# A transformer block on one core: the last attention group divided in its own rows, new item tables and a reordered prologue

**Profiler page.** How to read it: one execution, slowest core, us unless ns; L and a number is a source line. 1 busy time by engine, 2 the same in 40 slices (tenths; PEclk the granted TensorE clock), 3 DMA queues, 4 the chain that set the end, 5 groups by cost and what they waited for, 6 DMA issues and landing times.

```text
span 859.4 us, 12346 instructions
## 1 busy us (share of the span) xinstructions
PE 736.0 (86%) x4348; PEld 275.9 (32%) x4348; DVE 507.4 (59%) x1250; ACT 563.3 (66%) x584; POOL 159.4 (19%) x163
## 2 busy tenths in 40 slices
PE   1769797989997999999999999999899899955564
PEld 1332222333233333343333233433232223313232
DVE  6653824575513677868636887685046753704995
ACT  0216564867984677698876786897868889850331
POOL 5040030025101214071111140300102043002110
PEclk9989898999999999999999999999999899996655
DMA  3047087163846072726672635248556171011001
GB/s 105 12 126 110 8 262 126 23 105 120 154 126 108 2 113 60 112 55 158 136 147 64 98 74 81 47 114 147 124 110 99 26 143 31 15 36 52 1 0 50
DMA packets 31217, 74.75 MB, mean 87 GB/s; under 512 B 12452, under 2 KB 14116, under 8 KB 30636
## 3 DMA queue, kind: packets, MB, share of 16 engines
q1 hardware_dynamic: 26988, 64.43, 37.7%
q0 software_dynamic: 3072, 8.39, 3.5%
q10 hardware_dynamic: 1088, 1.05, 0.4%
HBM read 47.63 MB, written 21.76 MB: 81 GB/s over the span
## 4 chain that ended last, share of the span: by engine, by line
PE 52%; DVE 15%; ACT 12%; DMA 9%; issue 5%; SPq 4%; POOL 2%; DVEq 0%; ACTq 0%; POOLq 0%
PE o_ps L580 18%; PE s_ps L639 13%; ACT probs L715 8%; PE m_ps L489 5%; PE m_ps L536 4%; DMA sums<-o_sb 3%; DMA hid<-in_L_ffn_W 3%; DVE hid L1297 3%; PE m_ps L566 2%; PE m_ps L498 2%; DMA inv_dram<-sums 2%; PE m_ps L551 2%; PE m_ps L559 2%; ACT hid L701 1%; DMA parts_dram<-work 1%
## 5 line engine op out<-in xcount | busy, mean ns | idle before, releaser
L715 ACT ACTIVATE probs<-s_ps 128x1024 f32<-128x1024 f32 x512 | 491.7, 1023 | 165.4 <-PE s_ps L639 164.3
L580 PE MATMUL o_ps<-probs,vs 128*32 128x512 f32 x2048 | 277.6, 615 | 0.6 <-ACT probs L715 0.6
L639 PE MATMUL s_ps<-qh,kh 64*128 64x512 f32 x1024 | 215.4, 475 | 14.4 <-ACT probs L715 12.5
L639 PEld LDWEIGHTS s_ps<-qh,kh 64*128 64x128 f32 x1024 | 87.1, 188 | 183.2 <-ACT probs L715 146.9
L489 PE MATMUL m_ps<-xT,wqkv 128*128 128x512 f32 x128 | 70.9, 662 | 2.5 <-ACT xT L680 1.4
L580 PEld LDWEIGHTS o_ps<-probs,vs 128*32 128x32 f32 x2048 | 40.6, 108 | 82.7 <-issue 81.1
L1297 DVE SCALAR_TENSOR_TENSOR hid<-m_ps,sx,b_row 128x512 f32<-128x512 f32 x64 | 45.2, 745 | 17.6 <-PE m_ps L551 16.7
L946 POOL TENSOR_TENSOR h<-h,b_row 128x256 f32<-128x256 f32 x32 | 23.3, 729 | 168.3 <-DVE xq L1257 165.9
L536 PE MATMUL m_ps<-wp,attn 128*128 128x256 f32 x128 | 36.8, 431 | 19.9 <-POOL attn L962 19.9
L1118 DVE TENSOR_SCALAR qk<-m_ps,bqk 128x512 f32<-128x512 f32 x30 | 22.3, 747 | 45.5 <-PE m_ps L489 45.5
L953 POOL COPY vs<-vn 128x512 f32<-128x512 f32 x16 | 9.9, 621 | 198.3 <-PE o_ps L580 133.8
(11 more groups left out here) (147 smaller groups left out, 698.9 us busy)
## 6 DMA issues: line engine op xcount, KB each, us to landing
parts_dram<-work SPq DMA_DIRECT2D x32, 512.0 KB
qh<-parts_dram SPq DMA_DIRECT2D x90, 128.0 KB
kh<-parts_dram SPq DMA_DIRECT2D x30, 256.0 KB
attn<-o_sb SPq DMA_DIRECT2D x64, 64.0 KB, 2.4
a_div<-inv_dram SPq DMA_DIRECT2D x64, 64.0 KB
out_h<-h SPq DMA_DIRECT2D x4, 1024.0 KB, 8.1
kh<-parts_dram SPq DMA_DIRECT2D x30, 128.0 KB
kh<-parts_dram SPq DMA_DIRECT2D x30, 112.0 KB
```

Source lines behind the costliest of these rows:

```text
L580: last = nc.tensor.matmul(o_ps[32 * hh:32 * hh + 32, og % 2, :], vs[og // HALVES % 2][:, j, hh, :], probs[:, s % 2, hh, :], start=(j == 0) ...
L639: last = nc.tensor.matmul(s_ps[:, n % 2, a, :], kh[g % 2][r, p, j * P:(j + 1) * P], qh[g % 2][r, p, half * HALF:(half + 1) * HALF], start= ...
L715: nc.scalar.activation(probs[:, s % 2, 2 * p:2 * p + 2, :], s_ps[:, n % 2, :, :], ACT.Exp).then_inc(exp_done, 1)
```

**Timings so far.**

| | before |
|---|---|
| time, median of 3 runs (lowest to highest) | 863.4 us (861.02 to 863.54) |
| the profiled execution's own time / its span | 861.15 us / 859.4 us |
| mean granted TensorE clock | 0.932 |
| busy: TensorE / VectorE / ScalarE / GpSimd | 736.0 / 507.4 / 563.3 / 159.4 us |
| exponentials (L715) | 512, 491.7 us in sum |
| stretch of the score slots | from about 62 to about 765 us |

**Task.**

```python
h = jnp.take(projection, idx, axis=0)                       # 4 x 1024 x 256
x = layernorm(h)
q, k, v = split_heads(x @ W_qkv + b_qkv)                    # 16 heads of 16
q_row_2 = max over rows of (sum over columns of |q|) ** 2   # one number per head
k_col_2 = max over columns of (sum over rows of |k|) ** 2   # one number per head
sim = -(q_row_2 - 2 * (q @ k.T) + k_col_2) / (fro(q) * inf(x.T))
h = h + concat_heads(softmax(sim) @ v) @ W_proj + b_proj
y = layernorm(h)
h = h + bitlinear(gelu(bitlinear(y, W1, b1)), W2, b2)       # ternary W, rows rounded to 8 bits
```

**Patch.** The last group of the last sequence is no longer moved and divided through DRAM: the sums are inverted in place (divide_last), a matmul with a picking matrix spreads them over the 32 rows of each head, VectorE multiplies o_sb by them, and the projection takes these rows by a third product with the matching rows of W_proj (wp_last). The last sequence's rows are stored in four transfers of two tiles. The tables FULL and FIRST assign the items to other slots; the load of the feed-forward weights goes from slot 13 to slot 20, its first use from 22 to 37, and the transposes of FULL from slots 3 to 6 to slots 0 to 3. In the prologue the statistics come ahead of the splits, and the queries are placed ahead of the fold, two of the four into o_ps; only the addition of the column that the fold makes follows it.

```diff
 FULL = {
-    3: [("xT", 0)], 4: [("xT", 1)], 5: [("xT", 2)], 6: [("xT", 3)], 7: [("proj", 0)], 8: [("proj", 1)],
-    9: [("proj", 2), ("proj", 3), ("store", 0)], 10: [("proj", 4), ("proj", 5), ("proj", 6)],
-    11: [("proj", 7), ("rstd", 0)], 12: [("ka", 0)], 13: [("xq", 0), ("k", 0)], 14: [("xq", 1), ("k", 1)],
-    15: [("xqT", 0), ("xqT", 1)], 16: [("xsum", 0), ("xq", 2), ("qa", 0), ("xq", 3)], 17: [("q", 0)],
...
-    59: [("gT", 7), ("split", ("q", 1))], 60: [("down", 7)], 61: [("stats", 1)], 63: [("norm", 1)],
+    0: [("xT", 0)], 1: [("xT", 1)], 2: [("xT", 2)], 3: [("xT", 3)], 4: [("qa", 0), ("q", 0)], 5: [("ka", 0)],
+    6: [("k", 0)], 7: [("proj", 0)], 8: [("proj", 1)], 9: [("proj", 2), ("proj", 3), ("store", 0)],
+    10: [("xsum", 0), ("proj", 4), ("proj", 5)], 11: [("proj", 6)], 12: [("proj", 7)],
+    13: [("rstd", 0), ("load", 0), ("qa", 1)], 14: [("xq", 0), ("q", 1), ("xq", 1)],
...
+    57: [("down", 5), ("gq", 7)], 58: [("down", 6), ("stats", 1)], 59: [("va", 3)], 60: [("v", 3)],
+    61: [("gT", 7)], 62: [("norm", 1), ("down", 7)],
 }
...
 FIRST = {
...
-    0: [("c.qa", 2)], 1: [("c.q", 2)], 2: [("c.qa", 3)], 3: [("c.q", 3), ("c.sq", 1)],
...
-    12: [("c.split", ("q", 1))], 13: [("wload", 0), ("ka", 0)], 14: [("k", 0)], 16: [("qa", 0), ("q", 0)],
...
-    22: [("wabs", 0), ("q", 2)], 23: [("qa", 3), ("absq", 0)], 24: [("q", 3), ("wsum", 0)],
...
+    20: [("wload", 0), ("qa", 3)], 21: [("q", 3), ("absq", 0)], 22: [("qrow", 0)], 23: [("ka", 0)],
...
+    37: [("wabs", 0), ("ka", 3)], 38: [("k", 3)], 39: [("stat", 0)], 40: [("va", 1), ("fold", 0)],
...
+    55: [("split", ("q", 1)), ("wT", 3)], 58: [("stats", 1)], 59: [("norm", 1)],
...
     55: [("gT", 6)], 56: [("down", 6)], 57: [("gT", 7)], 58: [("down", 7)], 60: [("base", 0)],
+    63: [("last_inv", 0)],
 }
...
 PRE_ITEMS = table(("head_stats", 0, 0), ("head_norm", 0, 0), ("xT", 0, 0), ("xT", 2, 0), ("head_stats", 1, 0),
                   ("head_norm", 1, 0), ("k", 0, 0), ("q", 0, 0), ("xT", 1, 0), ("xT", 3, 0), ("xsum", 0, 0),
                   ("k", 1, 0), ("q", 1, 0), ("v", 0, 1), ("sq", 0, 1), ("absq", 0, 1), ("fro", 0, 1),
-                  ("split", ("k", 0), 1), *[("place", ("k", p, j), 1) for j in range(2) for p in range(2)],
-                  ("sk", 0, 1), ("v", 1, 1), ("qrow", 0, 1), ("v", 2, 1), ("scale", 0, 1), ("diag", 0, 1),
-                  ("v", 3, 1), ("stat", 0, 1), ("split", ("q", 0), 1), ("gather", 0, 1), ("fold", 0, 2),
-                  *[("place", ("q", p, j), 2) for j in range(2) for p in range(2)])
-
-TAIL_ITEMS = table(*[("proj", t, 0) for t in range(NT)], ("rstd", 0, 0),
+                  ("sk", 0, 1), ("qrow", 0, 1), ("scale", 0, 1), ("diag", 0, 1), ("v", 1, 1),
+                  ("split", ("k", 0), 1), ("stat", 0, 1), *[("place", ("k", p, j), 1) for j in range(2) for p in range(2)],
+                  ("split", ("q", 0), 1), ("v", 2, 1), ("v", 3, 1),
+                  *[("place", ("q", 1, j), 2) for j in range(2)], *[("place", ("q", 0, j), 2) for j in range(2)],
+                  ("fold", 0, 2), ("placed", 0, 2), ("placed", 1, 2), ("gather", 0, 2))
+
+TAIL_ITEMS = table(("last_bc", 0, 0), ("last_div", 0, 0), ("last_inv", 1, 0), ("proj", 0, 0), ("proj", 1, 0),
+                   ("last_bc", 1, 0), ("last_div", 1, 0), *[("proj", t, 0) for t in range(2, NT)], ("rstd", 0, 0),
                    *[(name, range(t, t + 1) if name == "gelu" else t, n + 2)
                      for n in range(-1, NT + 2)
-                     for name, t in (("xq", n + 1), ("turn", n - 2), ("up", n), ("gelu", n),
-                                     ("xqT", n + 1), ("gq", n - 1), ("down", n - 2)) if 0 <= t < NT],
-                   ("store", 0, 0), ("store", 1, SLOTS - 1))
+                     for name, t in (("xq", n + 1), ("turn", n - 2), ("up", n), ("gelu", n), ("xqT", n + 1),
+                                     ("gq", n - 1), ("down", n - 2), ("rows", n - 2)) if 0 <= t < NT],
+                   ("store", 0, 0))
...
-            if name in UNITS_OF:
+            if name in UNITS_OF and (name != "place" or arg[0:2] != ("q", 1)):
...
+        wp_last = sb("wp_last", [P, D])
+        sum_pick = sb("sum_pick", [P, P])
...
         grow = sb("grow", [P, N])
+        last_inv = grow
...
+            def place_pair(arg, bank):
+
+                which, p, j = arg
+                w = 0 if which == "k" else 1
+                pe.wait_ge(setup_step, FILLS)
+                pe.wait_ge(part_ready, w + 1)
+                for c in range(2):
+                    last = nc.tensor.matmul(bank, place[:, w, c, p * P:(p + 1) * P].bitcast(F32R),
+                                            rings[w][c][:, j * HALF:(j + 1) * HALF].bitcast(F32R),
+                                            start=(c == 0), stop=(c == 1))
+                return last
...
+                if it[0] == "last_bc":
+                    half = it[1]
+                    pe.wait_ge(last_ready, half + 1)
+                    pe.wait_ge(exp_done, B * SLOTS * PAIRS)
+                    nc.tensor.matmul(s_ps[:, 1, half, :], sum_pick[:], last_inv[:, half * HALF:(half + 1) * HALF],
+                                     start=True, stop=True).then_inc(last_full, 1)
...
+                if arg == ("q", 1, 0) or arg == ("q", 1, 1):
+                    place_pair(arg, o_ps[:, arg[2], :]).then_inc(o_placed, 1)
+                    return
...
                 elif name == "proj":
                     pe.wait_ge(o_norm, (beta + 1) * DT)
-                    for k in range(DT):
-                        last = nc.tensor.matmul(bank[:, 0:D], attn[:, k, arg * P:(arg + 1) * P],
-                                                wp[:, k, :], start=(k == 0), stop=(k == DT - 1))
+                    here = slice(arg * P, (arg + 1) * P)
+                    if b < B:
+                        for k in range(DT):
+                            last = nc.tensor.matmul(bank[:, 0:D], attn[:, k, here], wp[:, k, :],
+                                                    start=(k == 0), stop=(k == DT - 1))
+                    else:
+
+                        pe.wait_ge(last_done, arg * HALVES // NT + 1)
+                        pe.wait_ge(wp_last_in, 16 * GH)
+                        nc.tensor.matmul(bank[:, 0:D], attn[:, 0, here], wp[:, 0, :], start=True, stop=False)
+                        nc.tensor.matmul(bank[:, 0:D], attn[0:GH * HD, 1, here], wp[0:GH * HD, 1, :],
+                                         start=False, stop=False)
+                        last = nc.tensor.matmul(bank[:, 0:D], o_sb[:, here], wp_last[:], start=False, stop=True)
                     last.then_inc(unit_full, 1)
...
-                    for p in range(PAIRS):
-                        freed(pe, ROUNDS[-1][1][("place", ("q", p, half))])
+                    freed(pe, ROUNDS[-1][1][("place", ("q", 0, half))])
+                    pe.wait_ge(q_placed, half + 1)
...
-                elif name == "place" and arg[0:2] != ("q", 0):
+                elif name == "place" and arg[0] == "k":
                     which, p, j = arg
-                    dst = (kh if which == "k" else qh)[0]
-                    if which == "q":
-                        act.wait_ge(q_col_ready, 1)
                     act.wait_ge(setup_step, FILLS)
                     act.wait_ge(unit_full, u + 1)
-                    nc.scalar.activation(dst[:, p, j * HALF:(j + 1) * HALF], m_ps[:, u % 2, :], ACT.Identity,
-                                         bias=k_col[:] if which == "k" else q_col[:, p:p + 1])\
-                        .then_inc(free(u), 1)
+                    nc.scalar.activation(kh[0][:, p, j * HALF:(j + 1) * HALF], m_ps[:, u % 2, :], ACT.Identity,
+                                         bias=k_col[:]).then_inc(free(u), 1)
+                elif name == "placed":
+                    act.wait_ge(q_col_ready, 1)
+                    act.wait_ge(o_placed, arg + 1)
+                    nc.scalar.activation(qh[0][:, 1, arg * HALF:(arg + 1) * HALF], o_ps[:, arg, :], ACT.Identity,
+                                         bias=q_col[:, 1:2]).then_inc(q_placed, 1)
...
+                    sp.wait_ge(setup_step, FILLS)
+                    for hh in range(GH):
+                        sp.dma_start(wp_last[32 * hh:32 * hh + HD, :],
+                                     w_proj[D - (GH - hh) * HD:D - (GH - hh - 1) * HD, :]).then_inc(wp_last_in, 16)
...
+                elif name == "rows" and arg % 2:
+                    for t in (arg - 1, arg):
+                        freed(sp, base + first[("down", t)])
+                    here = slice(arg - 1, arg + 1)
+                    sp.dma_start(out_v[B - 1][:, here, :], h2[(B - 1) % 2][:, here, :]).then_inc(out_done, 16)
...
-                rows_out(B - 1, NG - 1)
-                inverses_in(B - 1, NG - 1)
+                pass
 
             run(setup, items_of, slot, close, sp)
-            sp.wait_ge(out_done, 16 * B)
+            sp.wait_ge(out_done, 16 * (B - 1 + NT // 2))
...
```

(114 more changed lines are left out.)

1 line of the change is left out of this document (removed), and 15 rows, old and new, of tables (FIRST, FULL).

**Estimate beforehand.** TensorE was taken as the limit in the attention rounds, with gains where it waits: 7 (start) + 4.5 (weights) + 10.5 (end) + 2 (last store) = 24 us, so 863.4 becomes 839 us, between 828 and 850.

**After the run.** New time over old: 0.945, so faster.

The kernel after takes 816.38 us, median of four runs (813.02 to 819.55), against 863.47 us: a ratio of 0.945, 95% interval 0.940 to 0.950. That is 47 us less, about twice the 24 us forecast. The profiled execution after has a span of 815.3 us, the one before 859.4 us.

What follows compares the result with a forecast made beforehand.

Steps and rivals of the forecast that it cites:

- for the other shifts in the tables I count nothing: Tables FULL and FIRST: all moved items except the feed-forward weights' load and first use counted 0 us, called the uncertain part.
- The weights' wait: First use of the feed-forward weights: moving load and use to later slots removes the wait, 4.5 of TensorE's 4.58 idle us.
- The strongest way to be slower: Transposes in slot 0, two slots behind the normalisation: six TensorE idles of 4.58 us, ending at 866 us; slower 0.04.
- The start: Before the first score matmul at 61.88 us: earlier query placements and overlapped value products save 7 us together.
- the placements done ahead of the fold: Prologue, 57.59 to 61.88 us: only one eviction left between guard-row copy and first scores, about 3.5 us less.
- the overlapped products: Prologue: value products fill TensorE while VectorE splits, giving about as much again as the placements' 3.5 us.
- The end: Last copy of o_sb to projection: picking matmul and VectorE multiplication replace 11.2 us of DRAM transfers and division; net 10.5 us.
- at the store: Last store, 4.3 us to the end: with a quarter of the rows left after the last tile, 2 us less.

**Why the prediction was wrong.**

The forecast was 839 us, from 828 to 850: 24 us less, of which 4.5 in the slots, 7 at the start and 12.5 at the end. It measured 816.4 us.

- **The step that failed: "for the other shifts in the tables I count nothing".** The forecast counted 4.5 us for the new tables, all at one wait. With the new tables alone, and the old prologue and tail, the kernel took 827.8 us, ratio 0.961 (0.957 to 0.964): 34 us less, where the whole change gave 47. This is the main cause of the measured outcome. Most of it is the table of the first sequence's round, FIRST: with the old FULL, the table of the second and third rounds, put back into the kernel after, it still took 818.0 us (ratio 0.949, 0.946 to 0.953, against 0.945, 0.940 to 0.950). FIRST was not run alone.
- **What the tables do.** TensorE takes its items in the table's order and stands where an input isn't there. In the slots its idle time fell from 45.7 to 23.4 us and the busy time of the same 4040 matmuls from 655.7 to 647.7 us. Before, the first round had 16.2 us of idle: 5.9 us at the feed-forward weights, 3.7 us at transposes in the slot of the normalisation that feeds them, 1.8 us behind a VectorE instruction stretched beside a GpSimd addition, and many shorter ones. The profile's page shows that as TensorE busy 9 tenths in nearly every slice, which reads like an engine at its limit; the sum over 700 us is what was missed.
- **The weights' wait itself was read rightly.** With only the first use of the weights moved, and the four items behind one another in later slots, the kernel took 856.2 us, ratio 0.992 (0.989 to 0.995), 7 us less where 4.5 was counted; the interval, 4 to 9 us, does not exclude the 4.5. The 10 us slice that was read cut off the idle's beginning: it is 5.9 us long, not 4.6. Whether the half clock behind it (a granted clock of 0.66 in the slice that was read) adds to that, this run leaves open.
- **The boundary between rounds was not read at all.** Before the second round, 2 MB of split heads are stored as the round begins, ahead of the sums of the last group on the same queue; the division ends 22.1 us into the round, TensorE comes to the projection of slot 7 at 17.6 us, and stands 4.6 us. In the kernel after the division ends at 17.8 us, and TensorE comes to slot 7 only at 19.4 us, because FULL now fills slots 0 to 6 with transposes and products: no wait is left there. But the new FIRST, which issues the stores earlier and in two pairs, does nearly all of it: with the old FULL put back TensorE came to the projection at 16.5 us, the division ended at 17.3 us, and the wait was 0.9 us. With the two last splits moved by hand, to slots 53 and 55, their four stores still went out together; the division ended at 20.7 us, and 4.3 us of wait were left.
- **The strongest way to be slower, six idles of TensorE at the new places of the transposes and elsewhere, did not come.** Transposes in slot 0 behind a normalisation in slot 62 cause no idle above 1 us in the second and third round. A new idle of 2.9 us does stand in each of these rounds at slot 39, at a statistic: the new FULL puts the GpSimd addition of the bias into slot 36, and it now runs beside the scalings for that statistic, three of which take 4.96 us together instead of 0.67. It is the same stretch that the new FIRST takes away.
- **The start: 7 us forecast, 4.8 us measured** between the first score matmuls (61.88 to 57.04 us); with the same prologue and one or both tables put back they came at 55.92 and 55.32 us, 6.0 and 6.6 us earlier. So this term was nearly right. Its first half, the placements done ahead of the fold, came as forecast: from the fold's end to the scores it now takes 1.0 us instead of 4.8. (Two of the four placements already ran at 54.38 us before, ahead of the fold's end; only the other two stood behind it.) Its second half, the overlapped products, came in part: the fold now waits for two value products in the order of VectorE, and begins at 52.84 us, only 1.3 us earlier than the 54.15 us of before.
- **The end: 10.5 us forecast ahead of the store, 6.8 us measured**, and 1.8 instead of 2 us at the store. The 11.2 us from the last copy through DRAM to the projection went to 1.4 us, 9.8 us less. But the third product and its smaller neighbour, with 64 rows, each cost as much as a full one (0.43 us in the middle, beside 0.38 us for the first). The projection became bound by TensorE, 1.69 us a tile instead of 1.10, and up to the square root behind it 3.8 us longer than before, where the forecast took off 0.7 us for everything that stood against the gain.
- **The parts overlap.** With the old tables and everything else new the kernel took 842.5 us, ratio 0.974 (0.970 to 0.977), 23 us less; 34 and 23 make 57, not 47. One overlap is shown: with the earlier start alone the weights' transfer took 15.8 instead of 22.2 us and TensorE's idle for it fell to 1.5 us, a wait that the tables take away too. Another can be read in the traces, but not its size: with tables and prologue together TensorE stands 2.7 us at the first transposes, which it doesn't with the tables alone, as the slots begin 5 us earlier, but the gather of the rows begins at 54.0 instead of 51.8 us, and VectorE waits 5.4 us for them. In the kernel with the old FULL, whose prologue and first round are the same, this idle was 1.0 us.
- **What stays open.** Moving thirteen items by hand, for the waits named in the trace, gave 842.3 us, ratio 0.973 (0.969 to 0.977), of the 0.961 that the whole tables give. Of the 7.2 us that its first round takes longer than with the new tables, 6.5 us are again idle of TensorE. So waits carry most of it; how much lies in the even spread of the items was not isolated, nor the share of the half clock, which no run changed by itself.

**What to carry to other kernels.**

When an engine works through a list in order, add up its idle time in the whole stretch and list every gap over half a microsecond with its releaser, before calling the stretch bound by it: 45 us in 700 look like "9 tenths" on the profile's page. A change of a schedule has to be costed gap by gap, for what it closes and for what it opens, and not by the one gap that the chain of waits shows. A small transfer that someone waits for has to be costed by what is on the queue ahead of it: here the same 16 KB took from 1.4 to 17.3 us, the longest right behind four bulk stores, and the transfers to be issued after it waited along. And an engine that isn't paced by the slots runs its items when its own waits allow, whatever slot they stand in, as GpSimd did with the moved addition.

**What the runs showed of the hardware.**

The reciprocal of 128x512 numbers on VectorE took eight times as long as a maximum with a constant over the same tile. The view of the tile grow, after (ns least, middle, most):

```profile
L1394 DVE TENSOR_SCALAR grow<-o_sb x2: 416/418/420, 718.8 to 731.5; 128x512 f32<-128x512 f32 x2
L1396 DVE RECIPROCAL grow<-grow x2: 3353/3354/3354, 719.2 to 732.0; 128x512 f32<-128x512 f32 x2
```

The Trainium skill ("VectorE: DVE Perf Modes", section "First, the fixed hardware budget") says that the reciprocal runs as an iterative divide with a repeat count of 8. The ratio here is 3354 / 418 = 8.0, but that does not show the count: against the copy of as many numbers out of PSUM (0.69 us, at 729.84 us after) the ratio is 4.9, and a reciprocal of 128x32 numbers took 343 ns, so that from 32 to 512 numbers a row each one more cost (3354 - 343) / 480 = 6.3 ns.

A scaling of 128x128 numbers on VectorE, 0.29 us elsewhere, took 3.04 us before the change, and ended as a GpSimd addition ended:

```profile
178.07 3.04 DVE L1163 TENSOR_SCALAR xn<-ident,fro 128x128 f32<-128x128 f32 x1
```

```profile
176.49 4.54 POOL L937 TENSOR_TENSOR h<-h,bp 128x2048 f32<-128x2048 f32 x1
```

178.07 + 3.04 = 181.11 us and 176.49 + 4.54 = 181.03 us. After the change the first round is free of this, but the second has it, and the third alike:

```profile
325.72 4.53 POOL L989 TENSOR_TENSOR h<-h,bp 128x2048 f32<-128x2048 f32 x1
325.77 4.96 DVE L1229 TENSOR_SCALAR xn<-ident,stat 128x128 f32<-128x128 f32 x3
```

The GpSimd addition ends at 330.25 us; the three scalings, 0.67 us together elsewhere, end at 330.73 us. The Trainium skill ("SBUF — State Buffer", section "SBUF: two separate sides") says that GpSimd and, in some kinds of instruction, VectorE share a pair of ports which the one that starts first holds for its whole length, while the other is blocked; the trace agrees with both pairs of lines. With the addition moved away from the statistics the scaling took 0.28 us, and the idle of 1.8 us behind it was gone.
